# A linear-attention and routed-expert layer on one core: the first expert's token list built and gathered ahead of the other seven

## The chip, the cores and the metric

The kernel runs on one core of a Trainium2 chip. The metric is device time in microseconds of one execution. Five engines work side by side and meet at semaphores: TensorE (PE: matmuls, and weight loads as PEld), VectorE (DVE), ScalarE (ACT), GpSimd (POOL), and SyncE (SP), which here only issues DMAs. Each works through its own instructions in order.

## What is computed

`x` holds 4096 tokens of 256 numbers. The output is the input plus two branches over its layer norm:

```python
xn = _layernorm(x, axis=-1)
# branch 1: causal linear attention, 16 heads of 16, chunks of 64, then a head norm and wo
q = (q @ fq1_w.T + fq1_b) * (q @ fq2_w.T + fq2_b)      # k likewise
o = (inter + intra).reshape(B, H, L, dk)
o = o * rsqrt(mean(o * o, axis=-1) + EPS) * norm_w
# branch 2: eight experts, each token goes to the most probable ones up to a share of 0.9
probs = softmax(xn @ router_w.T)
w = _top_p_weights(probs, 0.9)
for e in range(8):
    y = silu(xn @ gate_w[e].T) * (xn @ up_w[e].T) @ down_w[e].T
    out = out + y * w[:, e:e + 1]
```

## The kernel before

**Blocks.** Phase one runs over 8 blocks (rounds, `s` from 0 to 7) of 512 tokens. A round makes projections, scores (`scores(s, quad)` on PE, eight `masked_scores` on DVE), the running state, the values, the head norm (`squares`, `mean_squares`, `head_rstd`, `head_norm`) and the output projection of the block before; normalised tokens and expert weights go to a table in HBM. The last round (`last_round`, s = 7) has an order of its own on each engine.

**Lists.** For the experts each needs the list of its tokens. DVE chooses the experts (`choose`, ends in `sel`), PE makes ranks out of `sel` (`ranks`), DVE turns ranks into slots (`slots`) and one-hot tables `oh_hi` and `oh_lo` for 4 x 8 pairs of token group and expert, ACT multiplies `oh_hi` by the token number within a tile and by the tile number (`one_hot_tokens`, L584 and L587), and PE multiplies `oh_lo` with the result (`slot_tokens`, 32 products of 64 columns, L1284) and adds it up in a PSUM bank. DVE adds the bank to `idx_acc` and casts it into `idx_all` (`tab_ok`), all eight experts at once, L966 to L1041.

**Experts.** Phase two takes tiles of 256 gathered tokens; an expert has at least three (49 tiles in this input). For each tile POOL gathers rows from the table with two indirect DMAs into `xg` (L485), PE transposes them (`tokens`, L1439), ACT and DVE split them (`gT_hi`, `gT_lo`), PE does gate and up in four groups (`gate_up`, 48 matmuls of 256 columns), ACT and DVE make silu, `h`, `h_hi` and `h_lo`, PE does `down` (24 matmuls), ACT and DVE scale by the token weight into `ybuf`, and POOL scatters and adds the rows to the output with two indirect DMAs (L501), two tiles late. Every product is three matmuls of high and low parts (L1192 to L1194).

**The passage.** Tile 0 is the opening tile and stands inside the end of phase one. On PE it is written by hand in `opening_tile`: gate/up of tile 0, the mean squares of half 1, the output projection of block 7 (which needs `on_lo`, L941, from DVE), and down. The order on DVE around it is `tokens_lo(0)`, the counts (L1154 to L1159, `count_ok`), the head norms, four weight splits of expert 1 (`low_piece`, L1128), `outputs_low`. On each engine `TileCounts` loads the number of tiles of each expert from SBUF into registers. On POOL three zero scatters (`add_zeros`, L393) stand in the last two rounds, then the wait for `tab_ok`, an index copy (`next_index`, L476) and the first gather.

PE's own lines about it in `last_round`:

```python
slot_tokens(s, last_idx_bank, "add")
scores(s, 3)
pe.wait_ge(tab_ok, 1)
tokens(0)
values(s, 2)
values(s, 3)
mean_squares(s, 0, last_ms_banks)
```

`values(s, 2)` needs masked scores 0 to 6, `scores(s, 3)` needs 0 to 5, since they share PSUM banks.

## Time and profile before

| | us |
|---|---|
| median of 3 runs | 737.84 |
| lowest to highest | 737.15 to 739.43 |
| span of the profiled execution | 736.8 |
| TensorE busy | 700.3 (95%) |
| VectorE busy | 481.0 (65%) |
| ScalarE busy | 413.7 (56%) |
| GpSimd busy | 389.0 (53%) |

The span runs from the first to the last instruction of one profiled execution; for that execution nothing but its span is given, so what lies around it is read from the three timed runs, which are 0.4 to 2.6 us longer. PE is busy nearly all the time. In the 40 slices of the page, phase one fills the first 15 and the experts the rest; the passage lies between 255 and 294 us. The page also has the granted clock of TensorE in tenths of full speed for each slice.

### The profile page before, as it was taken

What the parts mean: (1) busy time and instruction counts of PE and PEld (TensorE: products, weight loads), DVE (VectorE), ACT (ScalarE), POOL (GpSimd) and SP (SyncE); (2) the same over time, 40 slices, a digit from 0 to 9 for tenths busy, and PEclk for the clock granted to TensorE, in tenths of its full rate; (3) what the DMA queues carried; (4) which work ended last, traced back from release to release, by engine and by line L of the source; (5) the groups of instructions that cost most, each with busy time, mean ns of one, the idle gap of its engine ahead of it and who ended that gap; (6) DMA issues with size and microseconds to landing.
All of it is one profiled execution on the core that took longest, in us unless ns stands there. A gap on an engine that the chain in (4) does not pass through costs nothing.

```text
span 736.8 us, 19657 instructions
## 1 busy us (share of the span) xinstructions
PE 700.3 (95%) x6664; PEld 653.4 (89%) x6665; DVE 481.0 (65%) x1071; ACT 413.7 (56%) x953; POOL 389.0 (53%) x408
## 2 busy tenths in 40 slices
PE   8989999999999967999999999999999999999991
PEld 7778888888888856999999999999999999999991
DVE  5789898898988856556557556555545555556551
ACT  4656667566676536546556556545545555546541
POOL 3063341433316523666666666666666666666663
PEclk9999999999999979999999999999999999999996
DMA  4412131211305232535435435335435434533332
GB/s 148 141 30 72 47 115 41 73 57 58 115 19 160 30 81 90 109 62 105 98 58 133 73 62 140 62 59 102 101 63 101 101 58 101 102 63 64 59 56 31
DMA packets 51867, 59.66 MB, mean 81 GB/s; under 512 B 9344, under 2 KB 48256, under 8 KB 51840
## 3 DMA queue, kind: packets, MB, share of 16 engines
q0 software_dynamic: 19776, 27.16, 22.9%
q1 hardware_dynamic: 32064, 32.16, 14.4%
q8 instruction: 14, 0.23, 0.1%
q14 instruction: 13, 0.11, 0.0%
HBM read 37.15 MB, written 22.15 MB: 80 GB/s over the span
## 4 chain that ended last, share of the span: by engine, by line
PE 36%; DMA 23%; issue 18%; POOL 11%; DVE 5%; POOLq 4%; ACT 2%; ACTq 0%; DVEq 0%
DMA out<-ybuf,s_idx 17%; PE A L1192 6%; PE A L1194 5%; DMA xg<-gather_table,g_idx 5%; PE A L1193 5%; POOL xg L485 5%; POOL out L501 4%; PE ring L1267 4%; PE ring L1240 3%; PE ring L1192 2%; PE ring L1193 2%; PE ring L1194 2%; POOL s_idx L497 1%; PE S L1240 1%; PE A L1284 1%
## 5 line engine op out<-in xcount | busy, mean ns | idle before, releaser
L501 POOL DMA_INDIRECT out<-ybuf,s_idx x98 | 161.8, 1651 | 62.1 <-POOL s_idx L497 46.3
L485 POOL DMA_INDIRECT xg<-gather_table,g_idx x100 | 102.2, 1022 | 93.7 <-issue 77.0
L1145 DVE TENSOR_TENSOR h_lo<-h,h_hi 128x256 fp32r<-128x256 f32 x196 | 83.6, 427 | 85.0 <-ACT h_hi L779 84.9
L779 ACT ACTIVATE h_hi<-h 128x256 fp32r<-128x256 f32 x196 | 81.9, 418 | 76.7 <-DVE h L1141 70.7
L1192 PE MATMUL ring<-w_hi,h_hi 128*128 128x256 f32 x392 | 113.8, 290 | 0.9 <-DVE h_lo L1145 0.7
L1192 PE MATMUL A<-gT_hi,w_hi 128*128 128x256 f32 x392 | 109.5, 279 | 1.5 <-issue 1.5
L1193 PE MATMUL ring<-w_lo,h_hi 128*128 128x256 f32 x392 | 109.1, 278 | 0.0
L1193 PE MATMUL A<-gT_lo,w_hi 128*128 128x256 f32 x392 | 109.1, 278 | 0.0
L1194 PE MATMUL ring<-w_hi,h_lo 128*128 128x256 f32 x392 | 109.1, 278 | 0.0
L1194 PE MATMUL A<-gT_hi,w_lo 128*128 128x256 f32 x392 | 109.1, 278 | 0.0
L1122 DVE TENSOR_SCALAR ybuf<-ring,w_tok 128x256 f32<-128x256 f32 x50 | 24.2, 484 | 85.2 <-DMA out<-ybuf,s_idx 73.5
L1192 PEld LDWEIGHTS A<-gT_hi,w_hi 128*128 128x128 f32 x392 | 73.8, 188 | 1.9 <-issue 1.7
L1192 PEld LDWEIGHTS ring<-w_hi,h_hi 128*128 128x128 f32 x392 | 73.7, 188 | 1.8 <-DVE h_lo L1145 1.5
L1193 PEld LDWEIGHTS ring<-w_lo,h_hi 128*128 128x128 f32 x392 | 73.8, 188 | 0.0
L1193 PEld LDWEIGHTS A<-gT_lo,w_hi 128*128 128x128 f32 x392 | 73.7, 188 | 0.1
L1194 PEld LDWEIGHTS ring<-w_hi,h_lo 128*128 128x128 f32 x392 | 73.7, 188 | 0.0
L1194 PEld LDWEIGHTS A<-gT_hi,w_lo 128*128 128x128 f32 x392 | 73.6, 188 | 0.0
L773 ACT ACTIVATE sg<-A 128x256 f32<-128x256 f32 x98 | 37.5, 382 | 42.0 <-PE A L1194 38.8
L758 ACT ACTIVATE ybuf<-ring,w_tok 128x256 f32<-128x256 f32 x50 | 23.7, 474 | 65.8 <-PE ring L1194 63.3
L423 POOL TENSOR_TENSOR yout<-yout,xr 128x512 f32<-128x512 f32 x14 | 18.2, 1302 | 70.3 <-ACT yout L644 70.3
L1194 PE MATMUL S<-gT_hi,w_lo 128*128 128x256 f32 x196 | 54.6, 279 | 0.0
L1194 PE MATMUL ring<-gT_hi,w_lo 128*128 128x256 f32 x196 | 54.5, 278 | 0.0
(243 smaller groups left out, 2043.1 us busy)
## 6 DMA issues: line engine op xcount, KB each, us to landing
w_raw<-wffn SPq DMA_DIRECT2D x72, 192.0 KB
xa<-x SPq DMA_DIRECT2D x8, 512.0 KB, 4.6
gather_table<-xna SPq DMA_DIRECT2D x8, 512.0 KB, 3.2
xr<-x SPq DMA_DIRECT2D x8, 512.0 KB, 4.3
out<-yout SPq DMA_DIRECT2D x8, 512.0 KB, 3.3
out<-ybuf,s_idx POOLq DMA_INDIRECT x104, 3.9
xg<-gather_table,g_idx POOLq DMA_INDIRECT x100
w_raw<-wqk_nat SPq DMA_DIRECT2D x1, 512.0 KB, 5.2
```

The lines of the kernel that those rows point to most:

```text
L485: pool.indirect_dma_start(out=xg[:, sub, :], out_offset=None, in_=table, in_offset=bass.IndirectOffsetOnAxis(ap=g_idx[:, sub:sub + 1], axi ...
L501: pool.indirect_dma_start(out=out, out_offset=bass.IndirectOffsetOnAxis(ap=s_idx[:, sub:sub + 1], axis=0), in_=ybuf[:, sub, :], in_offset= ...
L758: a.activation(ybuf[:, 0, :], O[0][:, 0:D], ACT.Copy, scale=w_tok[:, bass.ds(c, 1)]).then_inc(ya_ok, 1)
L773: a.activation(sg[:, ic, :], bank_gu(ic)[:, 0:FT], ACT.Silu).then_inc(silu_ok, 1)
L779: a.activation(h_hi[:, ic, :], h[:, ic, :], ACT.Copy).then_inc(hhi_ok, 1)
L1122: v.tensor_scalar(ybuf[:, 1, :], O[1][:, 0:D], w_tok[:, bass.ds(c + NE, 1)], None, ALU.mult).then_inc(yd_ok, 1)
L1145: v.tensor_tensor(h_lo[:, ic, :], h[:, ic, :], h_hi[:, ic, :].bitcast(F32), ALU.subtract).then_inc(hlo_ok, 1)
L1192: mm(out_ap, l_hi, r_hi, start=(k == 0), stop=False)
L1193: mm(out_ap, l_hi, r_lo, start=False, stop=False)
L1194: return mm(out_ap, l_lo, r_hi, start=False, stop=(k == n - 1))
L1240: last = mm(bank[:, n * 2 * P:(n + 1) * 2 * P], k[rows, half, tok], qz[rows, half, :, tok], start=True, stop=True, tile_position=(32 * g, 0))
L1267: last = mm(O[half][32 * g:32 * g + 32, t * P:(t + 1) * P], w, s_sb[:, (PAIRS * quad + g) % NS, n, :], start=False, stop=True, skip_group_ ...
```

## The change

- `last_round` on DVE chooses the experts ahead of masked scores 2 and 3; on PE the ranks go from behind the lists of block 6 to ahead of `values(s, 0)`.
- Of block 7 only expert 0 gets its one-hot rows, products and list at first (`first_tokens`, `first_list`, 4 products, `lists(0, 1)`). `tab_ok` follows that.
- POOL's first gather takes its indices straight from `idx_all`. The residual add of block 6, half 1, goes behind it.
- On PE the transposes of tile 0 go from ahead of `values(s, 2)` to behind it, in another bank; mean squares get other banks.
- The other seven experts: full `oh_hi` at the end of DVE's round, product with the token number on ACT (`rest_tokens`), product with the tile number on POOL (128x1024, behind both `squares_low`), `oh_lo` on DVE between the two head norms, 28 products on PE behind gate/up of tile 0 (`other_lists`), `lists(1, NE)` on DVE ahead of its part of the opening tile (`first_in`, for which POOL waits ahead of its tile loop).
- `heads_hi` (ACT) and `outputs_low` (DVE) of block 7 go into the opening tile, between its groups; the first four weight splits of expert 1 go to its end.
- The scaled output that the opening tile wrote and nobody sent is left out there.
- Zero scatters 2 and 3 are left out, and scatters are counted by a register of their own.
- PE loads the first two counts ahead of down in the opening tile.

```diff
+        first_bank = A[1]
-        last_ms_banks = [S[1], A[0]]
+        last_ms_banks = [A[3], S[1]]
...
-    add_zeros(0)
+    add_zeros()
     outputs_low(NBLK - 2, 0)
     outputs_low(NBLK - 2, 1)
-    add_zeros(1)
     add_residual(NBLK - 2, 0)
-    add_zeros(2)
-    add_residual(NBLK - 2, 1)
...
+    sent = pool.alloc_register("scatters_sent")
+    pool.reg_mov(sent, 1)
...
-        pool.wait_ge(scattered_a, (n + 1) * DMA)
-        pool.wait_ge(scattered_b, (n + 1) * DMA)
+        pool.wait_ge(scattered_a, pool.snap(sent) * DMA)
+        pool.reg_add(sent, sent, 1)
...
-    next_index(pool.snap(done))
-    gather()
+    pool.indirect_dma_start(
+        out=xg[:, 0, :], out_offset=None, in_=table,
+        in_offset=bass.IndirectOffsetOnAxis(ap=idx_all[:, 0:1], axis=0)).then_inc(gathered, DMA)
+    pool.indirect_dma_start(
+        out=xg[:, 1, :], out_offset=None, in_=table,
+        in_offset=bass.IndirectOffsetOnAxis(ap=idx_all[:, 1:2], axis=0)).then_inc(gathered, DMA)
+    add_residual(NBLK - 2, 1)
     squares_low(NBLK - 1, 0)
     squares_low(NBLK - 1, 1)
+    pool.wait_ge(slot_ok, NBLK)
+    g.tensor_tensor(oh_rhs[:, :, 1, :].rearrange("p (t e) n -> p t e n", t=TT),
+                    oh_hi[:, :, :].rearrange("p (t e) n -> p t e n", t=TT),
+                    tile_no[:, :].unsqueeze(2).unsqueeze(3).to_broadcast([P, TT, NE, NT // P]),
+                    ALU.mult).then_inc(rest_right, 1)
     pool.wait_ge(count_ok, 1)
     tiles = TileCounts(pool, n_tiles)
...
+    pool.wait_ge(first_in, 1)
     expert(0, False)
...
+    def first_tokens(s):
+
+        act.wait_ge(first_slots, 1)
+        a.activation(oh_rhs[:, 0:TT * NE:NE, 0, :], oh_hi[:, 0:TT * NE:NE, :], ACT.Copy,
+                     scale=part[:, 0:1]).then_inc(first_right, 1)
+
+    def rest_tokens(s):
+
+        act.wait_ge(slot_ok, s + 1)
+        a.activation(oh_rhs[:, :, 0, :], oh_hi[:, :, :], ACT.Copy, scale=part[:, 0:1]).then_inc(oh_ok, 1)
...
         keys_by_token(s, 1, [None, last_kt_bank])
-        one_hot_tokens(s)
+        first_tokens(s)
         outputs_copy(s - 1, 1)
         squares(s, 0)
-        tokens_hi(0)
+        tokens_hi(0, first_bank)
         token_weights(0)
         squares(s, 1)
         head_rstd(s, 0, last_ms_banks)
-        act.wait_ge(w_in, 2 * PIECES * DMA)
-        high_piece(1, 0)
-        high_piece(1, PW)
+        rest_tokens(s)
         head_rstd(s, 1, last_ms_banks)
-        heads_hi(s, 0)
-        high_piece(1, 2 * PW)
-        heads_hi(s, 1)
-        high_piece(1, 3 * PW)
...
-        outputs_a(t)
+        if opening:
+            act.sem_inc(ya_ok, 1)
+        else:
+            outputs_a(t)
...
         for ic in range(IC):
+            if opening and ic in (1, 2):
+                heads_hi(NBLK - 1, ic - 1)
...
         tokens_hi(t + 1)
+        if opening:
+            act.wait_ge(w_in, 2 * PIECES * DMA)
+            for piece in range(PIECES // 2):
+                high_piece(1, piece * PW)
...
+        if first:
+            chain.link(one_hot_rows(oh_hi, hi_iota, slot_hi, slice(0, TT * NE, NE)))
+            dve.sem_inc(first_slots, 1)
+            v.tensor_tensor(oh_rhs[:, 0:TT * NE:NE, 1, :], oh_hi[:, 0:TT * NE:NE, :],
+                            tile_no[:, :].unsqueeze(2).to_broadcast([P, TT, NT // P]), ALU.mult)
+            one_hot_rows(oh_lo, lo_iota, slot_lo, slice(0, TT * NE, NE)).then_inc(first_low, 1)
+            return
         one_hot_rows(oh_hi, hi_iota, slot_hi, slice(0, TT * NE)).then_inc(slot_ok, 1)
         chain.link(v.tensor_scalar(from_end[:, :], from_end[:, :], float(-BLK), None, ALU.add))
...
         softmax_tail(s, chain)
+        choose(s, 0, chain)
+        choose(s, 1, chain)
+        choose(s, 2, chain)
+        keys(s, 1)
         masked_scores(s, 2)
         masked_scores(s, 3)
-        choose(s, 0, chain)
-        keys(s, 1)
-        choose(s, 1, chain)
-        choose(s, 2, chain)
         slots(s, 0, chain, last_rank_bank)
         dve.wait_ge(oh_ok, s)
         chain.link(v.tensor_scalar(tile_no[:, :], tile_no[:, :], float(TT), None, ALU.add))
         dve.wait_ge(idx_ps, s)
-        slots(s, 1, chain, s_after=s)
-        one_hot(s, 0)
-        one_hot(s, 1)
+        slots(s, 1, chain, s_after=s, first=True)
         masked_scores(s, 4)
-        state(s, 1, [None, last_kt_bank])
-        add_indices(s, last_idx_bank, False)
-        dve.wait_ge(idx_ok, s + 1)
-        chain.link(v.scalar_tensor_tensor(idx_f[:, :, :], idx_acc[:, :, 1, :], float(P), idx_acc[:, :, 0, :],
-                                          ALU.mult, ALU.add))
-        v.tensor_copy(idx_all[:, 0:NE * (NT // P)], idx_f[:, :, :].rearrange("p e n -> p (e n)")).then_inc(tab_ok, 1)
+        dve.wait_ge(first_ps, 1)
+        lists(0, 1, chain).then_inc(tab_ok, 1)
         dve.wait_ge(table_in, DMA * NBLK)
         dve.wait_ge(wtab_in, DMA * NBLK)
         v.memset(h[:, :, 0:1], 0.0).then_inc(h_free, IC)
         v.memset(h[:, :, 3:4], 0.0).then_inc(wt_ok, 1)
         masked_scores(s, 5)
+        state(s, 1, [None, last_kt_bank])
         masked_scores(s, 6)
         masked_scores(s, 7)
+        one_hot_rows(oh_hi, hi_iota, slot_hi, slice(0, TT * NE)).then_inc(slot_ok, 1)
+
+    def lists(e0, e1, chain):
+
+        n = NT // P
+        acc = idx_acc[:, e0:e1, :, :].rearrange("p e a n -> p (e a n)")
+        chain.link(v.tensor_tensor(acc, last_idx_bank[:, e0 * 2 * n:e1 * 2 * n], acc, ALU.add))
+        chain.link(v.scalar_tensor_tensor(idx_f[:, e0:e1, :], idx_acc[:, e0:e1, 1, :], float(P),
+                                          idx_acc[:, e0:e1, 0, :], ALU.mult, ALU.add))
+        return v.tensor_copy(idx_all[:, e0 * n:e1 * n], idx_f[:, e0:e1, :].rearrange("p e n -> p (e n)"))
...
-        outputs_b(t)
+        if opening:
+            dve.sem_inc(yd_ok, 1)
+        else:
+            outputs_b(t)
...
             dve.wait_ge(hhi_ok, t * IC + (ic + 1))
             v.tensor_tensor(h_lo[:, ic, :], h[:, ic, :], h_hi[:, ic, :].bitcast(F32),
                             ALU.subtract).then_inc(hlo_ok, 1)
+            if opening and ic in (0, 1):
+                outputs_low(NBLK - 1, ic)
             if opening and ic in (1, 2):
                 add_residual(NBLK - 1, ic - 1, last_wo_banks)
         tokens_lo(t + 1)
+        if opening:
+            for piece in range(PIECES // 2):
+                low_piece(1, piece, PIECES)
...
-    tokens_lo(0)
+    tokens_lo(0, first_bank)
...
     v.memset(cum[0:1, 0, :], 0.0).then_inc(count_ok, 1)
     head_norm(NBLK - 1, 0, chain)
-    low_piece(1, 0, PIECES)
-    low_piece(1, 1, PIECES)
+    one_hot(NBLK - 1, 0)
+    one_hot(NBLK - 1, 1)
     head_norm(NBLK - 1, 1, chain)
-    outputs_low(NBLK - 1, 0)
-    outputs_low(NBLK - 1, 1)
-    low_piece(1, 2, PIECES)
-    low_piece(1, 3, PIECES)
+    dve.wait_ge(idx_ps, NBLK)
+    lists(1, NE, chain).then_inc(first_in, 1)
     tiles = TileCounts(dve, n_tiles)
...
+    def first_list(bank):
+
+        pe.wait_ge(first_low, 1)
+        pe.wait_ge(first_right, 1)
+        for t in range(TT):
+            o = mm(bank[:, 0:64], oh_lo[:, t * NE, :], oh_rhs[:, t * NE, :, :].rearrange("p a n -> p (a n)"),
+                   start=False, stop=(t == TT - 1), skip_group_check=True)
+        o.then_inc(first_ps, 1)
+
+    def other_lists(s, bank):
+
+        pe.wait_ge(oh_ok, s + 1)
+        pe.wait_ge(lo_ok, s + 1)
+        pe.wait_ge(rest_right, 1)
+        for e in range(1, NE):
+            for t in range(TT):
+                n = t * NE + e
+                o = mm(bank[:, e * 64:(e + 1) * 64], oh_lo[:, n, :],
+                       oh_rhs[:, n, :, :].rearrange("p a n -> p (a n)"),
+                       start=False, stop=(t == TT - 1), skip_group_check=True)
+        o.then_inc(idx_ps, 1)
...
         pe.wait_ge(qk_ok, 4 * s + 3)
         if not first:
             output_projection(s - 1, 0)
+        if last:
+            pe.wait_ge(t2_ok, 4 * s + 4)
+            ranks(s, last_rank_bank)
         values(s, 0)
...
-        opening_of(s, False)
+        opening_of(s, False, True)
         pe.wait_ge(qk_ok, 4 * s + 4)
         slot_tokens(s - 1, last_idx_bank, "open")
-        ranks(s, last_rank_bank)
         scores(s, 2)
         pe.wait_ge(y_ok, 2 * s + 1)
         keys_by_token(s, 1, [None, last_kt_bank])
         output_projection(s - 1, 1)
         values(s, 1)
         state(s, 1, [None, last_kt_bank])
-        slot_tokens(s, last_idx_bank, "add")
+        first_list(last_idx_bank)
         scores(s, 3)
-        pe.wait_ge(tab_ok, 1)
-        tokens(0)
         values(s, 2)
+        pe.wait_ge(kv_ok, 2 * s + 2)
+        tokens(0, first_bank)
         values(s, 3)
+        pe.wait_ge(y_ok, 2 * s + 2)
         mean_squares(s, 0, last_ms_banks)
...
         pe.wait_ge(glo_ok, 1)
         gate_up(0, 0, 0)
         gate_up(0, 0, 1)
+        pe.nop().then_inc(y_ps, SUB)
+        pe.wait_ge(s_ok, NPAIR * s + NPAIR)
         mean_squares(s, 1, last_ms_banks)
+        pe.wait_ge(ln_o_ok, 2 * s + 1)
         gate_up(0, 0, 2)
         gate_up(0, 0, 3)
+        other_lists(s, last_idx_bank)
         pe.wait_ge(ln_o_ok, 2 * s + 2)
         pe.wait_ge(onlo_ok, 2 * s + 2)
-        pe.nop().then_inc(y_ps, SUB)
         output_projection(s, 0, last_wo_banks)
+        pe.wait_ge(first_in, 1)
         output_projection(s, 1, last_wo_banks)
-        pe.wait_ge(ya_ok, 1)
-        pe.wait_ge(yd_ok, 1)
+        pe.wait_ge(count_ok, 1)
+        counts = TileCounts(pe, n_tiles)
+        counts.load_next(1)
         down(0, 0, 0)
         down(0, 0, 1)
         pe.wait_ge(y_ok, 2 * s + 4)
         down(0, 0, 2)
         down(0, 0, 3)
         pe.reg_add(done, done, 1)
+        return counts
     last_round(NBLK - 1)
-    opening_tile(NBLK - 1)
-    pe.wait_ge(count_ok, 1)
-    tiles = TileCounts(pe, n_tiles)
+    tiles = opening_tile(NBLK - 1)
```

Left out above: new semaphores and registers, the bank as an argument of `tokens`, `tokens_hi` and `tokens_lo`, the scatter counts in `outputs_a` and `outputs_b` (`t * DMA` for `(t + 2) * DMA`), and a row count with steps in `one_hot_rows`.

## Rows read from the trace of the kernel before

**Rows 1.** The page: span, TensorE's busy time, its granted clock in 40 slices.

```profile
span 736.8 us, 19657 instructions
...
PE 700.3 (95%) x6664; PEld 653.4 (89%) x6665; DVE 481.0 (65%) x1071; ACT 413.7 (56%) x953; POOL 389.0 (53%) x408
...
PEclk9999999999999979999999999999999999999996
```

**Rows 2.** Waits from 294 to 737: who for whom, us in total, times, longest.

```profile
POOL xg L485 <- issue: 73.8, 85, 2.1
...
POOL xg L485 <- ACT w_tok L749: 9.1, 5, 2.7
...
PE A L1439 <- DMA xg<-gather_table,g_idx: 4.4, 6, 1.3
```

**Rows 3.** Timeline of PE: start, duration, what, count, idle before and releaser.

```profile
260.71 1.11 PE L1284 MATMUL A<-oh_rhs,oh_lo 128*128 128x64 bf16 x32 [1.01 <-ACT oh_rhs L587]
264.54 0.80 PE L1240 MATMUL ring<-qz,k 32*128 32x256 f32 x2 [2.72 <-DVE s_sb L862]
...
269.55 1.09 PE L1439 MATMUL A<-ident,xg 128*128 128x128 f32 x4 [2.92 <-DMA xg<-gather_table,g_idx]
...
275.31 0.28 PE L1192 MATMUL A<-gT_hi,w_hi 128*128 128x256 f32 x1
...
282.42 0.35 PE L1192 MATMUL S<-wo_hi,on_hi 128*128 128x256 f32 x1 [0.84 <-DVE on_lo L941]
...
289.17 0.66 PE L1439 MATMUL A<-ident,xg 128*128 128x128 f32 x4 [1.47 <-DVE yout L961]
...
293.45 0.38 PE L1192 MATMUL A<-gT_hi,w_hi 128*128 128x256 f32 x1 [1.47 <-issue]
...
299.20 0.60 PE L1439 MATMUL A<-ident,xg 128*128 128x128 f32 x4
```

**Rows 4.** Windows of PE: from:to, length, busy (count), granted clock, DMA share, GB/s.

```profile
264.00:264.50 0.50, 0.00 (x0) 0.68 1.00 311
...
274.00:274.50 0.50, 0.50 (x16) 0.58 0.00 0
...
290.00:294.00 4.00, 2.04 (x15) 1.00 0.93 282
```

**Rows 5.** Timeline of DVE: columns as in the timeline of PE.

```profile
76.86 1.31 DVE L914 TENSOR_TENSOR slot<-slot,keep 128x32 f32<-128x32 f32 x1
...
249.27 1.22 DVE L862 TENSOR_TENSOR s_sb<-S,causal 128x1024 f32<-128x1024 f32 x1
...
253.68 1.10 DVE L894 TENSOR_SCALAR sel<-cum 128x32 bf16<-128x32 f32 x1
...
255.97 0.19 DVE L914 TENSOR_TENSOR slot<-slot,keep 128x32 f32<-128x32 f32 x1
...
257.99 2.36 DVE L926 TENSOR_TENSOR oh_lo<-lo_iota,slot_lo 128x2048 bf16<-128x2048 bf16 x2
...
263.04 0.29 DVE L1041 CAST idx_all<-idx_f 128x256 uint32<-128x256 f32 x1
...
285.00 0.42 DVE L1145 TENSOR_TENSOR h_lo<-h,h_hi 128x256 fp32r<-128x256 f32 x1 [0.48 <-ACT h_hi L779]
```

**Rows 6.** Timeline of POOL: columns as in the timeline of PE.

```profile
76.83 1.30 POOL L429 TENSOR_TENSOR sq_lo<-sq_raw,sq_hi 128x512 fp32r<-128x512 f32 x1 [1.22 <-ACT sq_raw L637]
...
265.25 1.04 POOL L485 DMA_INDIRECT xg<-gather_table,g_idx  x1 [1.14 <-issue]
266.59 0.98 POOL L485 DMA_INDIRECT xg<-gather_table,g_idx  x1 [0.30 <-issue]
```

**Rows 7.** Timeline of ACT: columns as in the timeline of PE.

```profile
258.96 1.69 ACT L587 ACTIVATE oh_rhs<-oh_hi,tile_no 128x256 bf16<-128x256 bf16 x4
...
282.02 1.28 ACT L785 ACT_TABLE_LOAD   x1
```

More of the change, by code:

```diff
@@ L262, in build @@
          gathered, xg_free, ghi_ok, glo_ok, gu_ps, silu_ok, h_free, hhi_ok, hlo_ok, y_ps, ya_ok, yd_ok,
-         wt_ok, scattered_a, scattered_b, pool_gate, dve_gate, pe_gate, act_gate, whi_ok) = [sems[n] for n in names.split()]
+         wt_ok, scattered_a, scattered_b, pool_gate, dve_gate, pe_gate, act_gate, whi_ok,
+         first_slots, first_low, first_right, first_ps, first_in, rest_right) = [sems[n] for n in names.split()]
         nat = w_raw[:, 0:2 * KC * D].rearrange("p (m c k) -> p m c k", m=2, c=KC)
@@ L545, in _ @@
             pool.reg_add(done, done, 1)
-            pool.wait_ge(scattered_a, (pool.snap(done) + 1) * DMA)
-            pool.wait_ge(scattered_b, (pool.snap(done) + 1) * DMA)
+            pool.wait_ge(scattered_a, pool.snap(sent) * DMA)
+            pool.wait_ge(scattered_b, pool.snap(sent) * DMA)
         @block.scalar
@@ L897, in choose, with slots @@
                     v.scalar_tensor_tensor(wgt[:, :, :], cum[:, :, :], TOP_P, pr[:, :, :], ALU.is_le, ALU.mult).then_inc(w_ok, 1)
-            def slots(s, step, chain, bank=rank_bank, s_after=None):
+            def slots(s, step, chain, bank=rank_bank, s_after=None, first=False):
                 if step == 0:
@@ L923, in one_hot_rows @@
             def one_hot_rows(table, numbers, slots2, rows):
-                n, m = rows.stop - rows.start, numbers.shape[1] // 2
+                n, m = len(range(rows.start, rows.stop, rows.step or 1)), numbers.shape[1] // 2
                 return v.tensor_tensor(
@@ L1326, in ranks, with opening_of @@
                 last.then_inc(rank_ps, 1)
-            def opening_of(s, first):
+            def opening_of(s, first, last=False):
                 pe.wait_ge(qk_ok, 4 * s + 1)
@@ L1432, in _, with tokens @@
             pe.reg_mov(done, 0)
-            def tokens(n):
+            def tokens(n, bank=A[0]):
                 pe.wait_ge(gathered, n * (SUB * DMA) + SUB * DMA)
@@ L1501, in opening_tile @@
                 pe.reg_add(done, done, 1)
+                return counts
             last_round(NBLK - 1)
-            opening_tile(NBLK - 1)
-            pe.wait_ge(count_ok, 1)
-            tiles = TileCounts(pe, n_tiles)
+            tiles = opening_tile(NBLK - 1)
             def expert(e, par, opening=False):
                 n = tiles.now()
-                if opening:
-                    tiles.load_next(e + 1)
-                else:
+                if not opening:
                     pe.wait_ge(wsplit, (e + 1) * PIECES)
```

32 lines of the change are left out of this document (15 added, 17 removed).

## The prediction, made before the changed kernel was run

> **What bounds the kernel now.** I read the page first: the span is 736.8 us, TensorE (PE) is busy 95% of it, and one slice in the middle has a lower granted clock; the last one is low only because PE has ended [rows 1]. So whatever is to be had lies in the few places where PE is idle or slow. The table of waits over the expert stretch (294 to 737) shows little there: PE waits 4.4 us in all, for gathers, in six places; POOL waits for the token weights only 5 times, on the first tiles, and later its own issue sets its pace [rows 2]. The first tiles are therefore paced by PE, and gather and scatter fall into step behind them. A start of tile 1 that moves by d moves the whole stretch by d: the shift is neither amplified nor eaten, as POOL's slack is not used up before tile 8 or so.
>
> What is left is the passage from round 7 to the experts. In the timeline of PE [rows 3] the reader sees four holes: 1.01 us before the slot lists (waits for ACT's eight-expert product), 2.72 us before the last scores (waits for DVE, which builds the index table first), 2.92 us before the first transposed tokens (waits for the gather), and 1.47 us before tile 1 (count loads). In the narrow windows the granted clock goes from 1.0 to 0.50 at about 264.2 (after the first two holes: some 3.7 us idle out of 4.8) and comes back at about 274.25, after 4.7 us of unbroken work from 269.55. Around 290 to 294, half idle, it stays at 1.0 [rows 4]. At 0.50 (1.2 of 2.4 GHz) four transposes take 1.09 us instead of 0.66 [rows 3]. Tile 1 begins at 293.45; that moment is what the change can move.
>
> **Part 1, the first list.** The choice of experts goes ahead of scores 2 and 3 on DVE. `sel` ends at 254.78 now. Two score masks (1.22 us, 1.14 from start to start) leave its path, and so does most of its own 1.10 us, since 32 columns take 0.19 us where POOL does not compute [rows 5]; it ends near 251. That gains nothing by itself: values(0) on PE now waits for mask 2 (which ends at about 253.0), and the slot chain on DVE still waits for the lists of block 6, which PE makes behind values(0). By this order the chain starts at 255.75 instead of 255.97, and PE reaches the place of the new list at 260.2 (the block ahead of it moves back by 0.6 us). There 4 products replace 32 that took 1.11 us [rows 3] (say 0.25), and three dependent DVE operations on up to 64 columns (0.19 us as at 255.97, 0.22 with the chaining) replace the 1.51 us from the end of the products, 261.82, to the end of the table, 263.04+0.29 = 263.33 [rows 5]. ACT's products by the tile number, 1.69 us [rows 7], leave the path. The table is ready at 260.5+0.7 = 261.2: 2.1 us gained.
>
> **Part 2, the gather.** From the table to the first gather instruction 1.92 us pass now, with a copy of the index and its chaining in them [rows 5, 6]. The copy goes; I take 0.9, bounds 0.6 and 1.92. The second gather follows 1.34 us behind the first, and the tokens are there 2.96 us later (266.59 to 269.55) [rows 3, 6]: 261.2+0.9+1.34+2.96 = 266.4. PE meanwhile: mask 5 runs from 261.2, scores(3) at 262.5 (2.0 us idle instead of 2.72), mask 6 from 263.7, values(2) at 264.95 (1.4 us idle), done at 266.5 if the clock stays at 1.0. Transposes at 266.5, values(3) to 268.0, mean squares to 268.5; ACT and DVE split the tokens in 0.63+0.7 us beside it. Gate/up of the opening tile begins at 268.55 instead of 275.31: **6.8 us earlier**. Nothing queued behind is hurt: POOL does the residual add and the squares (1.30 each [rows 6]) after the gathers, by 267.2, ahead of the mean squares that need them. SP's store and load of block 6 and 7, which wait for that add, slip to 266, and the residual of block 7 is wanted only after 280. The two zero scatters sat in waits of POOL for ACT's copies and are worth nothing; without that cover they would cost 1.6 us each, as the scatters do.
>
> **Part 3, the opening tile gives back most of it.** The other seven lists now stand inside it.
> - POOL multiplies a whole `oh_rhs` half, 128x1024, behind the squares of half 1 (which run 269.25 to 270.55). Its rate on 128x512 is 1.30 us [rows 6], so 2.6 us, to 273.15. No row has this form in bf16; bounds 1.3 and 5.2.
> - DVE's two one-hot halves `oh_lo` (2.36 us [rows 5]) are ready to start at 271.1, in the middle of that. The row of DVE at 76.86 shows what happens then: an operation on 32 columns with two SBUF inputs takes 1.31 us, exactly as long as POOL's product that began 0.03 us ahead of it [rows 5, 6]; at 256 us, with POOL not computing, the same line takes 0.19. So they run 273.2 to 275.5.
> - PE has ended gate/up 0 to 3 at 274.65 (48 matmuls in 5.75 us [rows 3], mean squares between), waits 0.9 us, makes the 28 products by 276.6. DVE's sums and cast for seven experts take 1.35 us: `first_in` at 278.05.
> - Only then does DVE come to h(0). Each h, h_hi, h_lo step costs 0.45+0.45+0.35 (DVE waits 0.48 for ACT in it [rows 5]); the two `outputs_low` stand behind h_lo(0) and h_lo(1), and ACT's `heads_hi` between them. By this chain the second ends at 282.5: 278.35+1.43+0.6+1.45+0.65. PE, which needs both halves for the output projection, is idle from 276.6 to 282.6: **6.0 us**, where now it waits 0.84. The idle time before is covered by nothing else in PE's order.
> - After such a hole the clock is at 0.50 with near certainty (it fell after less [rows 4]). If it comes back 4.7 us later, as it did, the 24 matmuls of the projection (2.8 us at full clock) last until 287.7, the second residual add until 288.7, down(0) and down(1) until 289.1. Tokens(1) at 289.1, now 289.17 [rows 3].
> - From there the order is the old one: token weights, h_hi(3), h_lo(3), down(3), 2.65 us to its end. The counts are loaded beside matmuls, so that of the 1.47 us ahead of tile 1 some 0.2 stay (bounds 0.1 and 1.47). Tile 1 at 289.1+2.65+0.25 = 292.0 instead of 293.45. ACT's table load of 1.28 us [rows 7] and the weight splits of expert 1 (four pieces each on ACT and DVE, 2 us) fall beside PE's waits or gate/up of tile 1: the second expert is not wanted before tile 3.
>
> **The sum:** 2.1 and 1.0 us of list and gather, some 3.7 us of slow clock, and 1.25 us of count loads gained; 5.1 us of new waiting and 1.5 us of new slow clock paid: 1.4 us net, 735.4 for the span, against the median of 737.84 (1.0 above this span; the runs reach from 737.15 to 739.43) **736.4 us**. (The profiled execution is known by its span alone.) That is 0.2%, below the 0.3% (2.2 us) that a measurement of this kernel can tell from no change.
>
> A rule of the Trainium skill speaks against the change here. SBUF — State Buffer (Who interferes with whom) says that a VectorE instruction with two SBUF inputs and a GpSimd one that reads SBUF exclude each other for the whole instruction, whichever was first; the trace agrees, 1.31 us against 0.19. By it the one-hot products wait as I have them; if only the short ones were held, the whole would come out some 2 us lower.
>
> **Rivals.**
> - The clock falls in the first passage as well. For it: 3.4 us idle within 4.5 us from 260.5, close to what it fell after; against it: the idle time is cut in two by 1.1 us of scores, and 50% idle at 290 did not do it. Price: values(2), transposes and values(3) at half clock, 2.0 us (up to 2.9), and all behind shifts. 738.4.
> - The hole in the opening tile is smaller: POOL's product takes 1.3 us, or DVE's is not held by it, or the clock survives. Held time of 2.1 us gone, or half clock gone (2.25 us): 733.6 to 735. For it: PE is at full clock until 276.6; against: two rows above.
> - POOL's product is slow. At 5.2 us everything behind it moves by 2.6: 739.0; together with the first rival 741. It decides from 4.0 us, where the gain is nil. For it: bf16 with a broadcast operand, which no POOL row has.
> - The first list is not earlier, since its ranks or block 6 hold it: then only the count loads are gained and the hole stays: about 739.
>
> **How the numbers follow.** Forecast 0.50 (735.2 to 737.6, by when the clock comes back and the count loads), clock falls twice 0.22, smaller hole 0.17, slow product 0.07, list not earlier 0.04. The range 733.4 to 739.0 leaves out the rest of the last two and the far end of the third. Faster by over 0.3% (below 735.6): the smaller hole and a tenth of the forecast and more, 0.27; slower by over 0.3% (above 740.0): parts of the first, third and fourth rival, 0.10; within 0.63.
>
> **What would show it.** Right: gather instruction near 262, gate/up near 268.5, PE idle some 6 us ahead of the projection with DVE's `on_lo` as its releaser, `oh_lo` product stretched beyond 1.22 us under POOL's, clock 0.50 for some 5 us there, tile 1 at 291 to 293, unchanged periods after it. Wrong: a hole of 3 us or less, a low clock between 264 and 271, a POOL product far from 2.6 us, gathers late in tiles 2 to 5.

## The result, and the profile after

The changed kernel took **732.29 us** (median, 731.43 to 733.77) beside 738.19 of the kernel before on the same chip: ratio 0.992, 95% interval 0.990 to 0.994. That is 0.8% faster and below the range of 733.4 to 739.0. The profiled execution has a span of 729.9 us against 736.8.

The page of the changed kernel: span, busy times, clock by slices, and part 4, the shares of the chain that ended last. It answers to [rows 1].

```profile
span 729.9 us, 19697 instructions
...
PE 698.2 (96%) x6664; PEld 654.2 (90%) x6665; DVE 489.5 (67%) x1075; ACT 416.0 (57%) x949; POOL 380.8 (52%) x404
...
PEclk9999999999999998999999999999999999999997
...
PE 90%; DVE 5%; issue 1%; ACT 1%; DMA 0%; POOL 0%; DVEq 0%; ACTq 0%; POOLq 0%
```

The same line of part 4 in the page of the kernel before, which the prediction had not used:

```profile
PE 36%; DMA 23%; issue 18%; POOL 11%; DVE 5%; POOLq 4%; ACT 2%; ACTq 0%; DVEq 0%
```

PE is busy 95% in one and 96% in the other, yet the chain that decides the end runs 52% through DMAs, issue and POOL before (23, 18 and 11), and 1% after. The two lines say who sets the pace, not what that costs; where the time was made has to be read from the passage and the expert stretch apart.

**The passage** follows the prediction closely up to the last scores, and then departs from it. Timeline of PE, changed kernel (start, duration, what, count, idle before and releaser; answers to [rows 3]):

```profile
260.08 0.28 PE L1336 MATMUL A<-oh_rhs,oh_lo 128*128 128x64 bf16 x4
262.33 0.48 PE L1281 MATMUL ring<-qz,k 32*128 32x256 f32 x2 [1.97 <-DVE s_sb L885]
...
264.81 0.86 PE L1291 MATMUL ring<-q,kv 128*128 128x128 f32 x4 [1.34 <-DVE s_sb L885]
...
267.48 1.12 PE L1505 MATMUL A<-ident,xg 128*128 128x128 f32 x4
...
270.14 0.28 PE L1233 MATMUL A<-gT_hi,w_hi 128*128 128x256 f32 x1
...
276.34 0.98 PE L1348 MATMUL A<-oh_rhs,oh_lo 128*128 128x64 bf16 x28
283.98 0.55 PE L1233 MATMUL S<-wo_hi,on_hi 128*128 128x256 f32 x1 [6.66 <-DVE on_lo L971]
...
290.57 0.60 PE L1505 MATMUL A<-ident,xg 128*128 128x128 f32 x4
```

First list 260.08 (260.2 predicted), scores(3) after 1.97 idle (262.5, 2.0), values(2) 264.81 (264.95). Then the first rival took place in this execution: windows of PE (from:to, length, busy of PE, PEld, DVE, ACT, POOL, granted clock, DMA share, GB/s; answers to [rows 4]) show the clock gone at 265.5, back behind 268.5, and gone once more in the hole ahead of the projection.

```profile
264.50:265.00 0.50, 0.19 (x1) 0.19 (x2) 0.50 (x2) 0.00 (x0) 0.50 (x1) 1.00 0.00 0
...
267.00:268.00 1.00, 1.00 (x15) 0.62 (x8) 0.44 (x1) 0.00 (x0) 0.00 (x0) 0.50 1.02 322
...
270.00:276.00 6.00, 6.00 (x50) 5.89 (x49) 4.54 (x9) 5.37 (x8) 3.15 (x2) 1.00 0.03 10
...
285.00:288.00 3.00, 3.00 (x16) 3.00 (x16) 0.98 (x2) 0.00 (x0) 0.18 (x1) 0.50 0.05 20
```

So gate/up of the opening tile began at 270.14 instead of the forecast's 268.55, tokens(1) at 290.57, and tile 2's tokens at 298.95 against 299.20 [rows 3]. **The passage brought 0.25 us in this pair of executions, and the span shrank by 6.9.** The rest, 6.6 us, came behind tile 2, where the prediction had put nothing: 5.6 between the tokens of tile 2 and those of the last tile, 1.0 behind them. The 0.25 is one draw: over the profiled executions of all kernels below, tile 2's tokens came at 299.2 to 302.1 with the old passage (five kernels) and at 296.6 to 300.6 with the new one (eight); the two below 298 (a1_passage, c2_shift16) are those whose clock stayed at 1.00 from 264 to 270.

**The expert stretch.** Waits from 294 to 737 in the changed kernel: who for whom, us in total, times, longest (answers to [rows 2]). First all waits of PE, then those of POOL's gathers and of DVE's scaled output.

```profile
PE ring L1233 <- DVE h_lo L1183: 0.3, 1, 0.3
```

```profile
POOL xg L482 <- issue: 57.1, 73, 1.5
...
POOL xg L482 <- ACT w_tok L763: 17.1, 13, 1.5
...
DVE ybuf L1157 <- DMA out<-ybuf,s_idx: 15.0, 13, 1.7
```

And the last of these in the kernel before:

```profile
DVE ybuf L1122 <- DMA out<-ybuf,s_idx: 73.5, 38, 2.6
```

PE's six waits for gathers (4.4 us) are gone. POOL waits for others 13 times instead of 5: it is now early. DVE, which waited for the previous scatter on 38 tiles, does so on 13. POOL's lag has become a lead.

A cycle of POOL's loop shows the difference. Timeline of POOL, kernel before:

```profile
594.73 0.77 POOL L476 COPY g_idx<-idx_all 128x2 uint32 x1
596.93 1.03 POOL L485 DMA_INDIRECT xg<-gather_table,g_idx  x1 [1.43 <-issue]
```

Changed kernel:

```profile
626.42 0.76 POOL L473 COPY g_idx<-idx_all 128x2 uint32 x1
628.50 1.03 POOL L482 DMA_INDIRECT xg<-gather_table,g_idx  x1 [1.32 <-issue]
```

Between the end of the index copy and the gather, where POOL executes only register, branch and semaphore instructions, 1.43 us pass before and 1.32 after; this is the usual value inside an expert (1.16 stands ahead of an expert's second tile, 1.50 to 1.54 ahead of its first). No line there was meant to become faster.

### The profile page after: what moved, and what is told of

Read it like the earlier page. It is cut to its first block, busy times and chain, and to the rows that moved or that the text cites. A ratio compares the mean times of both kernels' runs of the same rounds, so it can differ in the third digit from the quotient of the medians.

```text
span 729.9 us, 19697 instructions
## 1 busy us (share of the span) xinstructions
PE 698.2 (96%) x6664; PEld 654.2 (90%) x6665; DVE 489.5 (67%) x1075; ACT 416.0 (57%) x949; POOL 380.8 (52%) x404
## 4 chain that ended last, share of the span: by engine, by line
PE 90%; DVE 5%; issue 1%; ACT 1%; DMA 0%; POOL 0%; DVEq 0%; ACTq 0%; POOLq 0%
PE A L1233 12%; PE A L1235 11%; PE A L1234 11%; PE ring L1233 10%; PE ring L1234 10%; PE ring L1235 10%; PE ring L1308 4%; PE S L1233 3%; PE S L1235 3%; PE S L1234 3%; PE ring L1281 3%; PE A L1505 3%; PE S L1281 1%; PE A L1375 1%; PE ring L1291 1%
## 5 line engine op out<-in xcount | busy, mean ns | idle before, releaser
L482 POOL DMA_INDIRECT xg<-gather_table,g_idx x98 | 99.0, 1010 | 84.6 <-issue 58.6
L1179 DVE TENSOR_TENSOR h<-sg,A 128x256 f32<-128x256 f32 x98 | 41.3, 421 | 36.0 <-ACT sg L792 32.2
```

The lines of the kernel that those rows point to most:

```text
L482: pool.indirect_dma_start(out=xg[:, sub, :], out_offset=None, in_=table, in_offset=bass.IndirectOffsetOnAxis(ap=g_idx[:, sub:sub + 1], axi ...
L1179: v.tensor_tensor(h[:, ic, :], sg[:, ic, :], bank_gu(ic)[:, FT:2 * FT], ALU.mult).then_inc(h_free, 1)
```

## The experiments

Three theories for the missing term were set against each other: the scatter count in a register (*register*, later *content*), the two zero scatters, and the passage carried into the stretch. Ratios are to the kernel before on the same chip, with their 95% intervals. The groups of runs (a and b, c, d, e) were on different chips, so times in us from different groups compare to about 1 us only. "Gap" is the idle time between POOL's index copy and its next gather. A trace is one execution, and not always a typical one: those of c2_shift16, a1_passage and e2_passage_fast took 733.30, 737.69 and 734.26 us, the fastest of their runs.

**b1_register** and **b2_zeros**: parts of the change alone, in the kernel before.

```diff
+            sent = pool.alloc_register("scatters_sent")
+            pool.reg_mov(sent, 3)
...
-                pool.wait_ge(scattered_a, (n + 1) * DMA)
-                pool.wait_ge(scattered_b, (n + 1) * DMA)
+                pool.wait_ge(scattered_a, pool.snap(sent) * DMA)
+                pool.wait_ge(scattered_b, pool.snap(sent) * DMA)
+                pool.reg_add(sent, sent, 1)
```

> The kernel before with one edit: POOL's scatters wait against a register that counts them (from 3), in place of (n + 1) worked out from the number of tiles done. Theory 1 (POOL's own issue paces the expert stretch, and the counter takes about 0.12 us a tile off it): the idle time between the index copy and the gather falls from 1.43 to 1.31 us, PE's waits for gathers (4.4 us) nearly go, and the span falls by 5 to 7 us, to 730 to 732; tile 1 begins at 293.4 as before. Theory 2 (the gain comes from the passage or from the zero scatters that went, and the counter is nothing): the time stays within 1 us of before.

Measured 738.06 us, 1.0003 (0.9990 to 1.0015), gap 1.44. The register is worth nothing here.

```diff
-            add_zeros(1)
-            add_zeros(2)
...
-            pool.reg_mov(sent, 3)
+            pool.reg_mov(sent, 1)
```

> b1_register with zero scatters 2 and 3 left out as well (the register starts at 1, ACT and DVE wait for t scatters instead of t + 2). Theory 1: within 1 us of b1_register. Theory 2: if the zero scatters were what cost the time, 5 to 7 us below before while b1_register is not.

Measured 737.02, 0.9986 (0.9974 to 0.9997), gap 1.44. About 1 us, not six, at this loop's place.

**a1_passage**: the changed kernel with the old count and all three zero scatters, so the passage alone (and a loop at another place).

```diff
-            add_zeros()
+            add_zeros(0)
...
+            add_zeros(1)
             add_residual(NBLK - 2, 0)
+            add_zeros(2)
...
-                pool.wait_ge(scattered_a, pool.snap(sent) * DMA)
+                pool.wait_ge(scattered_a, (n + 1) * DMA)
```

> The changed kernel with its counter and its missing zero scatters undone: three zero scatters and waits for (n + 1) scatters as before, all of the new passage kept. Theory 1: the whole gain goes, span 736 to 738, PE waits again for gathers late in the expert stretch, 1.43 us between index copy and gather. Theory 2 (passage): stays near 730 to 731.

Measured 741.74, 1.0055 (1.0038 to 1.0072): **slower** than before, though its tile 1 began early (tokens(1) at 288.25). Its gap is 1.54 us, and PE waits 6.6 us for gathers in ten places. Two kernels whose loops hold the same instructions (b1 and the changed one) had gaps of 1.44 and 1.32, and this one with the old loop of before had 1.54 against 1.43. What differs is where the loop stands in POOL's stream. That gave the theory *placement*.

**a2_low**: the changed kernel with the halves of the last outputs ahead of the lists instead of inside the opening tile.

```diff
+                heads_hi(s, 0)
+                heads_hi(s, 1)
...
-                    if opening and ic in (1, 2):
-                        heads_hi(NBLK - 1, ic - 1)
...
-                    if opening and ic in (0, 1):
-                        outputs_low(NBLK - 1, ic)
...
+            outputs_low(NBLK - 1, 0)
+            outputs_low(NBLK - 1, 1)
```

> The changed kernel with ACT's heads_hi and DVE's outputs_low of block 7 ahead of the opening tile (and of the seven lists on DVE) instead of inside it. By the working of the prediction the hole ahead of the output projection (6.66 us in the changed kernel) shrinks to 1 to 1.5 us, the clock stays at 1.0 there, tokens(1) comes at about 286 instead of 290.6 and tile 1 at 288.5 instead of 293.2. If a shift of tile 1 carries through the expert stretch: span 725 to 726. If POOL's loop is the bound there and takes the shift away: 728 to 730.

Measured 728.66, 0.9872 (0.9849 to 0.9895). The hole of 6.66 us is 1.06 us, with no low clock behind it; timeline of PE, a2_low:

```profile
279.32 0.35 PE L1233 MATMUL S<-wo_hi,on_hi 128*128 128x256 f32 x1 [1.06 <-DVE on_lo L971]
```

Tokens(1) come 3.5 us earlier (287.08), and the median is 3.6 us lower. In the two profiled executions 2.6 of the 3.5 us arrive at the last tile's tokens (710.85 against 713.45), so a shift is carried for the most part, not shown to be carried in full. Expected were tokens(1) at 286 and a span of 725 to 726 if all is carried; the span was 727.3.

**Moving the loop and nothing else.** The next kernels have more counter instructions ahead of POOL's tile loop, at a place where POOL stands waiting for the table. Behind them c1_shift6 is the changed kernel instruction for instruction. One of the calls adds nothing to the stream, so 7 calls shift by 6.

```diff
+            for _ in range(7):
+                pool.sem_inc(pool_gate, 1)
+
             pool.wait_ge(tab_ok, 1)
```

> The changed kernel with 6 more counter instructions (sem_inc on a semaphore nobody waits for) in GpSimd's stream ahead of its tile loop, at a place where GpSimd stands waiting for the table; everything behind them is the same instruction for instruction, and the loop now stands where it stands in b2_zeros (its inner loop's gather is instruction 165 of the stream instead of 159). Theory placement (the wait 'issue' between the end of the g_idx copy and the gather depends on where the loop stands in the stream): that gap goes from 1.32 to 1.44 us as in b2_zeros, PE waits for gathers again (some 3 us), 735.5 to 737 us. Rival content (the gap is shorter because the changed kernel's loop holds other instructions or because its tables and semaphores lie elsewhere): gap 1.32, 732.3. Rival passage (the gain was carried from the passage): 732.3 too, whatever the gap.

Measured 736.52, 0.9969 (0.9957 to 0.9981). **Six idle instructions cost 4 us**: the gap is 1.43, PE waits again. Its waits, 3.1 us against 0.3, are about half of what the stretch from tile 2's tokens to the last tile's grew by (420.4 against 414.5 us); the rest lies in rows that count as PE busy (416.85 against 414.22) and is not explained. Timeline of POOL and all waits of PE from 294 to 737, c1_shift6:

```profile
595.49 0.78 POOL L476 COPY g_idx<-idx_all 128x2 uint32 x1
597.70 1.03 POOL L485 DMA_INDIRECT xg<-gather_table,g_idx  x1 [1.43 <-issue]
```

```profile
PE A L1508 <- DMA xg<-gather_table,g_idx: 2.6, 5, 1.1
PE ring L1236 <- DVE h_lo L1186: 0.5, 2, 0.3
```

The next two have `range(17)` and `range(33)` there.

> The changed kernel with 16 counter instructions ahead of the loop: the inner loop's gather is instruction 175, as in b1_register. Theory placement: gap 1.44, and single gaps of 2.1 us at two or so of the expert changes as in b1_register, PE waits for gathers some 5 us, 736.5 to 738. Rival content or passage: 732.3 with a gap of 1.32 and no gap of 2.1.

Measured 736.84, 0.9977 (0.9960 to 0.9993), gap 1.44; the 2.1 us gaps that were expected here did not come, and PE waited 1.9 us for gathers where some 5 were expected.

> The changed kernel with 32 counter instructions ahead of the loop (gather 191). Theory placement with a pattern that repeats every 32 instructions: as the changed kernel, gap 1.32, 732.3. Placement with another repeat: another gap, 1.44 or 1.54, and 735 to 741. Rival (more instructions at the head of the stream cost by themselves): slower than the shift of 6 and of 16. Rival content: 732.3.

Measured 732.81, 0.9919 (0.9894 to 0.9944), gap 1.34 and no waits of PE for gathers: 32 more instructions cost nothing, 6 cost 4 us. Both have the same loop and the same passage, so neither of these nor the mere number of instructions makes the difference.

c4_shift58 is b2_zeros with `range(59)`, d1_shift18 the kernel before with `range(19)`, d3_shift3 the changed kernel with `range(4)`.

> b2_zeros (the kernel before with a register count of the scatters and without the two zero scatters; its passage is the old one) with 58 counter instructions ahead of the loop: its inner loop's gather is instruction 223, which is 64 behind that of the changed kernel (159). Theory placement with a repeat of 64 (or 32): the gap falls from 1.44 to 1.32, and the kernel with the old passage takes 732 to 733, all of the gain of the change without its passage. With another repeat: gap 1.44 or above, 737 or slower. Rival content or passage: 737.0.

Measured 734.80, 0.9949 (0.9928 to 0.9969), gap 1.34, no waits: placement again, 0.37% (2.7 us) below b2_zeros, yet above the 732 to 733 that were expected and 2 us above the changed kernel at an equally fast place (c3_shift32). That difference is the passage.

> The kernel before, whole, with 18 counter instructions (sem_inc on a semaphore nobody waits for) ahead of GpSimd's tile loop, which puts its inner loop's gather at instruction 191, 32 behind the changed kernel's 159. Nothing of the change is in it. Theory placement: the gap between g_idx copy and gather falls from 1.43 to 1.33 us, PE's waits for gathers go from 4.4 us to about none, and the kernel before takes 734 to 736 with more instructions in it than it has now. Rival content (its loop has other instructions than the changed one, a wait worked out in two register steps, and these set the gap): gap 1.43, 738.

Measured 737.68, 0.9989 (0.9976 to 1.0003). The gap fell to 1.34 as expected, **the time did not follow**: 0.8 us, which the interval does not tell from nothing, where 2 to 4 were expected, and PE still waits 3.3 us. Its timeline of POOL has this ahead of an expert's second tile, where the changed kernel has 1.16:

```profile
611.52 0.77 POOL L479 COPY g_idx<-idx_all 128x2 uint32 x1
614.49 1.04 POOL L488 DMA_INDIRECT xg<-gather_table,g_idx  x1 [2.20 <-issue]
```

PE's longest wait stands behind it (timeline of PE, d1_shift18):

```profile
619.87 0.66 PE L1442 MATMUL A<-ident,xg 128*128 128x128 f32 x4 [1.46 <-DMA xg<-gather_table,g_idx]
```

> The changed kernel with 3 counter instructions ahead of the loop: gather 162, which no kernel so far has had. Theory placement says that the gap is fixed by the place, not which value this place has: 1.32 gives 732.3, 1.44 gives 736.5, 1.54 gives 740, and it is the relation of gap and time that is tried. If the gap falls under 1.32 the time should stay at 732, since PE waits for no gather as it is. Rival (PE's waits for gathers have another source than the gap): a time that does not go with the gap.

Measured 737.12, 0.9978 (0.9964 to 0.9991), gap 1.44: three instructions are enough, and gap and time go together.

**d2_low_shift6** is a2_low with `range(7)`, its loop at the slow place.

> a2_low (the changed kernel with the halves of the last outputs ahead of the other experts' lists; 728.7) with its loop at the place of c1_shift6 (gather 165). Theory that the passage's gain is carried whatever the loop's gap: 728.7 + 4 = 732.5 to 733. Rival (at the slow place GpSimd paces the stretch and swallows what the passage gains): 735.5 to 736.5, as c1_shift6.

Measured 731.45, 0.9907 (0.9884 to 0.9930), gap 1.43: below both expectations, and about 5 us below c1_shift6. By the medians the place costs 2.6 us (0.35%) beside a2_low, but the two intervals overlap, the four runs spread from 728.92 to 732.80, and in the profiled execution (730.35) it costs nothing: from tile 2's tokens to the last tile's 415.3 us, in a2_low 415.4. With the passage this early the price of the slow place is not settled.

**d4_product**: a2_low with POOL's product ahead of its last squares, in time that both POOL and DVE had free.

```diff
             squares_low(NBLK - 1, 0)
-            squares_low(NBLK - 1, 1)
             pool.wait_ge(slot_ok, NBLK)
             g.tensor_tensor(oh_rhs[:, :, 1, :].rearrange("p (t e) n -> p t e n", t=TT),
...
                             ALU.mult).then_inc(rest_right, 1)
+            squares_low(NBLK - 1, 1)
```

> a2_low with GpSimd's product (tile number times oh_hi, 1.90 us) put ahead of its last squares_low, into GpSimd's idle time from 266.9 to 271.8 in which VectorE has little to do either. Theory: VectorE's two oh_lo are held by it now (3.57 us against 2.36 before the change), so they fall to some 2.4 to 2.6, everything behind them to h(0) comes 1 us earlier, and the kernel takes 727.5 to 728. Rival (what holds the passage there is something else, the table or the gate): 728.7 as a2_low. The loop's place is the same, so the gap stays 1.32.

Measured **726.69**, 0.9843 (0.9830 to 0.9856), the lowest median of all and under the 727.5 to 728 that were expected. Its interval just overlaps that of a2_low; the rows are the firmer evidence. Timeline of DVE and of POOL, changed kernel:

```profile
272.68 3.56 DVE L956 TENSOR_TENSOR oh_lo<-lo_iota,slot_lo 128x2048 bf16<-128x2048 bf16 x2
```

```profile
272.13 1.89 POOL L530 TENSOR_TENSOR oh_rhs<-oh_hi,tile_no 128x1024 bf16<-128x1024 bf16 x1
```

The same two in d4_product:

```profile
273.58 2.35 DVE L956 TENSOR_TENSOR oh_lo<-lo_iota,slot_lo 128x2048 bf16<-128x2048 bf16 x2
```

```profile
267.49 1.89 POOL L529 TENSOR_TENSOR oh_rhs<-oh_hi,tile_no 128x1024 bf16<-128x1024 bf16 x1 [0.64 <-DVE oh_hi L956]
```

DVE's products were held for 1.2 us of POOL's 1.89; freed, their list's sums start at 278.19 instead of 279.09 in a2_low.

**The long gaps.** Before, b1, a1 and d1, which have three zero scatters, each show two gaps of 2.1 to 2.2 us, near 444 and 615; no kernel with one zero scatter does. At the same step of other experts 1.16 stands in the kernel before, so a stall is 0.94 us. The last two kernels put this to the test, both at the fast place. e1_zeros_fast is the changed kernel with the zero scatters back (`range(23)`), e2_passage_fast is a1_passage with `range(25)`.

```diff
-            add_zeros()
+            add_zeros(0)
...
+            add_zeros(1)
             add_residual(NBLK - 2, 0)
+            add_zeros(2)
...
-            pool.reg_mov(sent, 1)
+            pool.reg_mov(sent, 3)
```

> The changed kernel with the two zero scatters put back (three passes of zeros as before, six indirect DMAs instead of two), scatters still counted by the register, and with its loop at the fast place (gather at instruction 191, by 22 counter instructions). Theory stall (a stall of 0.9 us comes twice in the expert stretch at a certain number of indirect DMAs, and the zero scatters move it): the gap ahead of the gather is 2.2 us at cycles 18 and 37 as in d1_shift18 and the kernel before, against 1.3 elsewhere, PE waits for the gathers behind them 1 to 2 us in all, and the kernel takes 733.5 to 735.5. Rival (the 2.1 us gaps belong to the old passage or the loop's place): no such gap, 732.5 to 733.

Measured 738.24, 0.9995 (0.9979 to 1.0012; 733.66 to 739.47). The two gaps came back at 445.8 and 615.2 with 2.21 and 2.20 us, so the zero scatters make them. The price was larger than expected, 5.4 us beside c3_shift32. PE waits 4.4 us for gathers in this execution; 2.0 of them follow the two gaps, 1.3 stand at 345.4, where no such gap is.

> a1_passage (the change's passage alone, three zero scatters, scatters counted by the loop's own count; 741.7, gap 1.54) with its loop at the fast place (gather 191, by 24 counter instructions). Theory placement: gap 1.33, and 734 to 736, some 7 us faster than the same kernel without the added instructions. Rival (the form of the wait, worked out in two register steps, makes the gap of 1.54): 741 to 742.

Measured 737.46, 0.9991 (0.9974 to 1.0008), gap 1.34: 4.3 us faster than a1_passage with 24 instructions more. The form of the wait does not make the gap, the place does. The 734 to 736 that were expected were missed; the zero scatters are there as in e1. But its profiled execution, 734.26 us, has both stalls (2.21 and 2.20) and PE waits 0.5 us in all: what the stalls cost differs from one execution to the next.

In the changed kernel a stall of the same length exists, but ahead of a scatter (timeline of POOL; usually 0.96 stands there):

```profile
623.28 1.82 POOL L499 DMA_INDIRECT out<-ybuf,s_idx  x1 [1.91 <-issue]
```

All runs in one table. "Gather at" is the place of the loop's first gather, counted in POOL's built stream, which no trace shows; between kernels that differ by idle instructions alone the differences are exact, between loops with the old and the new scatter wait they are less sure. "Gap" is the usual one inside an expert; "waits" PE's for gathers behind 294, and "stretch" the time from tile 2's tokens to the last tile's, both in the profiled execution, in which the granted clock of the stretch is 1.00 in every kernel.

| kernel | passage | zero scatters | gather at | gap | waits, us | stretch, us | ratio |
|---|---|---|---|---|---|---|---|
| before | old | 3 | 173 | 1.43 | 4.4 | 420.1 | 1 |
| b1_register | old | 3 | 175 | 1.44 | 5.4 | 420.1 | 1.0003 |
| d1_shift18 | old | 3 | 191 | 1.34 | 3.3 | 417.9 | 0.9989 |
| b2_zeros | old | 1 | 165 | 1.44 | 2.8 | 418.7 | 0.9986 |
| c4_shift58 | old | 1 | 223 | 1.34 | 0 | 414.8 | 0.9949 |
| a1_passage | new | 3 | 167 | 1.54 | 6.6 | 422.2 | 1.0055 |
| e1_zeros_fast | new | 3 | 191 | 1.34 | 4.4 | 419.1 | 0.9995 |
| e2_passage_fast | new | 3 | 191 | 1.34 | 0.5 | 415.2 | 0.9991 |
| c1_shift6 | new | 1 | 165 | 1.43 | 2.6 | 420.4 | 0.9969 |
| d3_shift3 | new | 1 | 162 | 1.44 | 2.6 | 419.4 | 0.9978 |
| c2_shift16 | new | 1 | 175 | 1.44 | 1.9 | 417.8 | 0.9977 |
| c3_shift32 | new | 1 | 191 | 1.34 | 0 | 414.5 | 0.9919 |
| after | new | 1 | 159 | 1.32 | 0 | 414.5 | 0.992 |
| d2_low_shift6 | new, halves early | 1 | 165 | 1.43 | 0.8 | 415.3 | 0.9907 |
| a2_low | new, halves early | 1 | 159 | 1.32 | 0 | 415.4 | 0.9872 |
| d4_product | and product early | 1 | 159 | 1.32 | 0 | 414.8 | 0.9843 |

The stretch is 414.5 to 415.4 us in every kernel with one zero scatter at the fast place, and 417.8 to 422.2 elsewhere, but for the profiled executions of d2_low_shift6 and e2_passage_fast. The chain of part 4 runs to more than half through DMAs, issue and POOL in these two as well (27, 17 and 10% in d2_low_shift6), at 415.3 and 415.2: it tells who leads and not the price.

## Why the prediction was wrong

- **The step that failed** is "The first tiles are therefore paced by PE, and gather and scatter fall into step behind them. A start of tile 1 that moves by d moves the whole stretch by d". The stretch was not a constant. The prediction had itself read that later POOL's "own issue sets its pace", 73.8 us in 85 gaps, and that PE waits 4.4 us for gathers, yet it gave the 443 us behind tile 1 no term. Before, POOL's loop set the pace: a cycle with one index copy and no wait for token weights takes 8.90 us (mean of 35) and PE needs 8.6 to 8.9 a tile, so POOL falls behind (a cycle at an expert change takes 9.3 to 9.5). In the changed kernel the same cycle takes 8.72. From tile 2's tokens to the last tile's it was 420.1 us before (299.20 to 719.33) and is 414.5 (298.95 to 713.45).
- **What changed the loop** was none of its work but its place, together with the two zero scatters. To the kernel before, the place alone brings 0.11% (d1, not clear of noise), the scatters alone 0.14% (b2), both 0.51% (c4): 3.8 us, of which most shows only when both are there. The passage adds 0.30% (c4 to c3), 2.2 us. Six instructions more put 3.7 to 4.2 us back (c1 beside c3 and beside the changed kernel). 29 gaps in c1_shift6 are longer by 0.11 us, 3.2 us in sum. Why the place matters is open.
- **"The two zero scatters ... are worth nothing"** failed as well. With the loop at a slow place they cost 1.0 us (b1 to b2), at the fast place 2.9 (d1 to c4) and 5.4 (e1 to c3), and with them come two stalls of 0.94 us ahead of gathers. That the stalls are what costs is argued and not shown: the price is a multiple of them, other waits of e1 stand elsewhere, and one execution of e2 has both at next to no price.
- **The net of the passage**, 1.4 us, was of the right size, in part by luck. With the loop equally slow it measured 0.17% (b2 0.9986, c1 0.9969, intervals that overlap), 1.3 us; at the fast place 0.30% (c4, c3), 2.2 us. But the forecast has the clock up in the first passage, and in most executions it was down. c1_shift6, the change at a slow place, took 736.52 us beside a forecast of 736.4; some 1 us of that is the zero scatters (b2), which the forecast had at nothing.
- **A term of its sum**: 1.5 us stand there for new slow clock, while its own working has 5.1 us for a projection of 2.8 us, so 2.3. The time of tile 1, 292.0, follows from the working. Measured was 293.19.
- **List and gather**: table at 261.06 (261.2), first gather 262.05 (262.1), second 263.38 (263.4).
- **The first rival** (the clock falls in the first passage too, 2.0 us) happened in the profiled execution of the changed kernel, gate/up 1.6 us late. In that of c2_shift16, with the same 1.97 and 1.34 us of idle time, it did not: PE's clock stayed at 1.00 from 264 to 270, tokens(1) came at 288.40 (289.1 predicted). Of the eight profiled executions with this passage the clock was low there in six, and high in those of a1_passage and c2_shift16. So 0.22 for it was too low, and it goes one way or the other from execution to execution.
- **POOL's product** took 1.89 us, not 2.6. DVE's products were held to its end as forecast, 3.56 us for the pair. By SBUF — State Buffer (Who interferes with whom) in the Trainium skill the exclusion lasts the whole instruction; the pair's 3.56 us here and the 2.35 in d4_product, where they stand apart, agree.
- **The hole** ahead of the projection was forecast as 6.0 us and measured 6.66, with DVE's `on_lo` as its releaser and the clock at 0.50 from 282.5 to 289 (some 5 us forecast). a2_low shows its worth: 3.6 us.
- **The count loads**: the gate/up of tile 1 no longer waits 1.47 us; 1.3 us of that were expected and are part of the net.

## What to carry to other kernels

Before holding a stretch constant, read the page's chain that ended last: if it runs through an engine that is half idle, that engine may pace the stretch, and busy shares do not show it. Where two engines need nearly the same time per tile (8.90 and 8.6 to 8.9 us here), a change far away can decide which of them leads; so give the loop of the issuing engine slack, and when a result has no mechanism, shift the loop by a few idle instructions before believing in any edit. Try such causes together as well as singly: here the place and the scatters brought 0.11% and 0.14% alone, and 0.51% together. Count a deferred task together with what it blocks: most of what the early list is worth came only when the output halves were taken out of its way (a2_low).

## What the hardware showed that was not expected

- The time of GpSimd's loop depends on where it stands in the instruction stream: with the first gather at instruction 159, 191 and 223 the way back to it takes 1.32 to 1.34 us, at 162, 165, 173 and 175 it takes 1.43 to 1.44, at 167 it takes 1.54. 159, 191 and 223 are 32 apart; of these the step from 159 to 191 is tried with one and the same loop (c3_shift32), and no kernel was run with other multiples. Runtime: NRT & Kernel Launch (Instruction fetch mechanics) in the Trainium skill tells of blocks of 256 instructions and of a fetch when a taken branch leaves the two that are held. Whether such fetches are what is seen was not tried; a value that returns after 32 is finer than a block of 256.
- With three zero scatters two stalls of 0.94 us come ahead of POOL's 79th and 155th indirect DMA, 76 of these apart, each time the gather of an expert's second tile (444.9 and 615.7 in the kernel before, 445.8 and 615.2 in e1). With one zero scatter there is one, ahead of the 157th, a scatter, in all ten kernels; ahead of the 80th 0.45 us stand instead of 0.30. They go with the number of DMAs issued to within two, so that number alone does not fix them; what they are was not tried.
- A product of 128x1024 in bf16 with a broadcast operand takes POOL 1.89 us, against 1.30 for 128x512 in f32 [rows 6].
- The granted clock is not a function of the program alone: after the same idle pieces (1.97 and 1.34 us) it fell to 0.50 at 265.5 in the changed kernel's execution and stayed at 1.00 in that of c2_shift16, and over the ten runs of c2_shift16 the mean granted clock goes from 0.982 to 0.989.
